# One transformer block with a routed feed-forward: three edits of the order of work

**Profiler page.** The page is one execution under the profiler, slowest core; times in us unless marked ns, Lnnn a source line. Parts: engine busy times, 40 slices in busy tenths (PEclk is TensorE's granted clock), DMA queues, the critical chain, the costliest instruction groups (busy, mean ns, idle before and its releaser), DMA issues.

```text
span 280.6 us, 5530 instructions
## 1 busy us (share of the span) xinstructions
PE 226.2 (81%) x1709; PEld 186.8 (67%) x1709; DVE 196.1 (70%) x566; ACT 123.0 (44%) x288; POOL 71.8 (26%) x90
## 2 busy tenths in 40 slices
PE   6988775978987997789778578996999999999600
PEld 2562454857865886567646347985999999999500
DVE  6564877575767789757876758978468777775366
ACT  4335622242653354526366435274134565555200
POOL 6021020011101111050100600453412544544472
PEclk9999999597999999979999977799599999999955
DMA  6999833764396004610703550211142343411093
GB/s 201 349 339 336 211 90 112 233 217 138 124 250 204 1 4 116 216 63 20 207 32 109 180 159 2 70 57 40 59 118 56 93 122 115 131 61 38 7 322 119
DMA packets 29973, 37.33 MB, mean 133 GB/s; under 512 B 4068, under 2 KB 24805, under 8 KB 29946
## 3 DMA queue, kind: packets, MB, share of 16 engines
q1 hardware_dynamic: 24234, 28.89, 34.8%
q0 software_dynamic: 1872, 4.23, 4.3%
q10 hardware_dynamic: 3840, 3.86, 4.2%
HBM read 16.60 MB, written 14.86 MB: 112 GB/s over the span
## 4 chain that ended last, share of the span: by engine, by line
PE 52%; DVE 23%; issue 7%; DMA 6%; ACT 4%; POOL 4%; SPq 4%; POOLq 0%; DVEq 0%; ACTq 0%
PE ST L1072 12%; PE Y L1072 6%; PE A L1072 5%; DVE rowmax L874 3%; PE SQ L1111 3%; PE SQ L1250 3%; SPq L434 3%; PE TB L1072 3%; PE Y L1125 3%; PE BB L1072 2%; DMA arena_hi<-m_lo 2%; PE ST L1092 2%; PE ST L1041 2%; DMA ysb<-in_wmod 1%; PE SQ L1107 1%
## 5 line engine op out<-in xcount | busy, mean ns | idle before, releaser
L874 DVE TENSOR_REDUCE rowmax<-SQ 128x2 f32<-128x256 f32 (+1 forms) x64 | 34.4, 551 | 16.1 <-PE SQ L1111 16.0
L599 ACT ACTIVATE PR<-ST 128x384 f32<-128x384 f32 x64 | 31.2, 492 | 30.1 <-PE ST L1092 24.2
L1111 PE MATMUL SQ<-arena_lo,arena_hi 126*128 126x256 f32 (+1 forms) x128 | 30.3, 324 | 0.0
L552 POOL DMA_INDIRECT ys<-V,target x23 | 22.4, 975 | 26.5 <-DVE target L1024 22.6
L1092 PE MATMUL ST<-arena_hi,arena_lo 128*128 128x256 f32 (+1 forms) x128 | 28.6, 307 | 0.0
L515 POOL DMA_INDIRECT xs<-rows,slot x16 | 16.2, 1010 | 40.3 <-DVE slot L841 36.7
L680 ACT ACTIVATE ra<-ST 128x176 f32<-128x176 f32 x39 | 12.4, 317 | 29.3 <-PE ST L1072 29.3
L1107 PE MATMUL SQ<-mask_b,ident_b 128*128 128x256 bf16 x64 | 19.1, 298 | 6.7 <-DVE rowmax L874 4.3
L527 POOL TENSOR_TENSOR ra<-ra,rb 128x256 f32<-128x256 f32 x8 | 7.8, 971 | 60.5 <-DVE rb L919 60.5
L1092 PEld LDWEIGHTS ST<-arena_hi,arena_lo 128*128 128x128 f32 x128 | 21.0, 206 | 1.1
L1111 PEld LDWEIGHTS SQ<-arena_lo,arena_hi 126*128 126x128 f32 x128 | 21.7, 212 | 0.0
(11 more groups left out here) (239 smaller groups left out, 666.8 us busy)
## 6 DMA issues: line engine op xcount, KB each, us to landing
wstage<-in_w SPq DMA_DIRECT2D x14, 352.0 KB
xs<-gb_bc SPq DMA_DIRECT2D x9, 520.0 KB, 9.1
xs<-gb_bc ACTq DMA_DIRECT2D x7, 520.0 KB, 4.2
PR<-xs SPq DMA_DIRECT2D x19, 130.0 KB, 2.1
arena_hi<-qk_hi SPq DMA_DIRECT2D x16, 128.0 KB, 3.0
arena_lo<-qk_hi SPq DMA_DIRECT2D x16, 128.0 KB, 2.9
spread<-mods SPq DMA_DIRECT2D x4, 384.0 KB, 4.2
wstage<-in_wmod SPq DMA_DIRECT2D x1, 1024.0 KB, 7.2
```

Of the source, the lines that this page charges most:

```text
L552: G.indirect_dma_start(out=ys[:, :], out_offset=bass.IndirectOffsetOnAxis(ap=target[:, j % XR:j % XR + 1], axis=0), in_=yrow[:, j % YR, :] ...
L599: nc.scalar.activation(PR[:, n % PSLOTS, :], ST[n % 2][:, 0:3 * P], ACT.Exp, scale=D ** -0.5)\
L874: VE.tensor_reduce(rowmax[:, t, col:col + 2], src, AX.X, ALU.max).then_inc(S["sq_free"], 1)
L1111: last = M(bk[:, e, 0:(t + 1) * P], unit(0, b, c)[0:Q_ROWS, at + t * P:at + (t + 1) * P], unit(1, b, c)[0:Q_ROWS, at:at + (t + 1) * P], st ...
```

**Old kernel.**

| what | value |
|---|---|
| time before, median of 3 | 282.6 us (281.33 to 284.82) |
| profiled execution | 282.42 us |
| its span in the trace | 280.6 us |
| TensorE matmuls busy | 226.2 us, 81% of the span |
| VectorE busy | 196.1 us, 70% |
| ScalarE busy | 123.0 us, 44% |
| GpSimd busy | 71.8 us, 26% |
| mean granted TensorE clock | 0.921 of full |

**Task.**

```
h = layernorm(x) * (1 + ca) + sa
q, k, v = split(h @ w_atten.T)           # 16 heads of 16, q and k rotated
y = softmax(causal(q @ k.T / 4)) @ v
x = x + ga * (y @ w_proj.T)
h = layernorm(x) * (1 + cb) + sb
probs = softmax(h @ gate_w.T)            # 8 experts, the best two are kept
for each token n and each kept expert e:
    y[n] += probs[n, e] * (silu(h[n] @ w1[e].T) * (h[n] @ w3[e].T)) @ w2[e].T
y = y + (silu(h @ sw1.T) * (h @ sw3.T)) @ sw2.T        # the shared expert
out = x + gb * y
```

**Modification.** The jobs start at step 65 instead of 68. The last group of values (group 15, of heads 60 to 63) is computed in step 64, where it was in step 65; the other groups keep their steps. In the second batch (b = 1, first step 16) send2 and send3 move from step 59 to step 63; the third batch's back "stats" is at step 61.

```diff
-BACK_SECOND = {**BACK_AT, "rank": 40, "send0": 41, "send1": 42, "send2": 43, "send3": 43}
+BACK_SECOND = {**BACK_AT, "rank": 40, "send0": 41, "send1": 42, "send2": 47, "send3": 47}
...
-JOBS = STEPS * B + 4
+JOBS = STEPS * B + 1
...
-                if step % GROUP == 1 and 0 <= step // GROUP - 1 < B * HEADS // GROUP:
-                    values(step // GROUP - 1)
+                group = B * HEADS // GROUP - 1 if step == B * HEADS else step // GROUP - 1
+                if (step % GROUP == 1 and 0 <= group < B * HEADS // GROUP - 1) or step == B * HEADS:
+                    values(group)
```

**Estimate beforehand.** Bound by the last batches' chain through TensorE, VectorE and GpSimd to ranking, scatters and row loads, with shared products as filler. 6 us won less 4.5 given back, about 1.5 to 2 gained: 280.6 us, range 276.8 to 284.4.

**After the run.** Run time went up by 0.92%.

The changed kernel takes 285.01 us (median of 37 runs, 281.83 to 288.63), the kernel before 282.03 us (37 runs, 279.79 to 285.54). The ratio is 1.0092, with a 95% interval of 1.0067 to 1.0117: slower by 0.9%, some 2.6 us. The ratio leaves disturbed executions out, which is why it is a little smaller than that of the two medians. The profiled execution took 283.7 us.

What follows compares the result with a forecast made beforehand.

Steps and rivals of the forecast that it cites:

- Two scatters moved away from in front of the third batch's inverse root: On GpSimd, second batch's scatters leave the third batch's root, freeing about 2.6 us; TensorE idled 3.32 us for its rows.
- the last values no longer stand behind that wait: On TensorE, the last values, 1.48 us, were to run before the wait for the third batch's rows.
- I count 6 won: Ahead of the last rank, 6 us won of about 11, since the products also delay the last batch's transposes.
- 11 us of idle time and lost clock: Ahead of the last rank: 4.4 us idle and some 4 us of clock from 160 to 180 us, plus the first idle stretch.
- the first idle stretch: TensorE's 3.32 us of idle time before the third batch's rows, counted into the about 11 us that could be won.
- Three products less behind the rank: Behind the last rank, less cover for scatters and row loads: TensorE waits about 4 us, then half clock; 4 to 5 us given back.
- The two added table loads on ScalarE: Two extra function-table loads on ScalarE, estimated from loads of 1.28 us: at most 2.6 us, mostly hidden.
- The way to the other side: Extra products before the last batch's transposes push its rank back the full 6 us, idle time stays: 285.5 us.

**Why the prediction was wrong.**

The forecast was 280.6 us, about 1.5 to 2 us gained; the kernel became slower by 0.9%, 285.01 us against 282.03. The main cause: TensorE works through its instructions in the order of the program (in the trace the first moved product, at 160.00, stands ahead of the third batch's gate, at 161.91, which comes one step later in the program), and three shared products put ahead of the last batch's ranking delay it. The scatters and row loads behind that ranking became what ends last, so that filler taken from behind it bought almost nothing. Counted inside the traces from the values of heads 56 to 59, the last rank came 3.57 us later, and the first expert's product followed it only 1.05 us sooner: 2.52 us lost. Another trace of the order of before has the rank 1.3 us later than this one, so the delay of the rank is 2.2 to 3.7 us, and its size is less firm than the loss itself.

The runs bear the cause out. The earlier jobs alone gave 1.0142, the other two edits alone 0.9969, and all three with one product moved in place of three 0.9995. A delay of the row loads alone, of about 2.0 us, cost nothing before the change (1.0011, interval 0.997 to 1.0052). In the changed kernel it gave 1.0172 in place of 1.0092; its interval, 1.009 to 1.0254, just takes in the latter, but in its trace TensorE waits 4.41 us for the rows.

Point by point:

- **Two scatters moved away from in front of the third batch's inverse root free about 2.6 us, and the last values no longer stand behind that wait.** Right in the place: TensorE's idle time ahead of the rows that need the root fell from 3.32 to 0.99 us. But that is no gain of its own. The values, computed one step earlier, now wait 1.23 us for ScalarE's probabilities, which the prediction put at nothing. With the jobs left where they were, another 1.45 us came back ahead of the gate, the distance from the values to the last rank was 33.24 us (33.27 and 34.60 in two traces of the order of before), and the whole was worth 0.3%, with an interval that reaches 1.
- **"I count 6 won" of 11 us of idle time and lost clock ahead of the last rank, which pays for the three products put there.** This is the step that failed. The products are 5.64 us of work, and the rank came 3.57 us later, so 2.1 us were won and not 6 (at most 3.4 against the other trace of the order of before). The prediction counted idle time as space for filler, but idle time from the values to the rank was 7.18 us before and 7.26 after. Much of it stood between two instructions of the back's own chain, which follow each other in TensorE's order with no product between them: 0.90 and 0.92 us before, 1.19 and 0.92 us after, for the same two waits on VectorE. The largest piece, 3.32 us ahead of the third batch's rows, came back in part in smaller ones, 1.23 us ahead of the values and 0.99 us ahead of the rows. What was won was clock, 0.95 for 0.85 over this distance. The 11 us were also nearer 10.5: the 4.4 us of idle time from 160 to 180 us hold 1.2 us of the first idle stretch.
- **Three products less behind the rank are 6 us of work, and 4 to 5 us of that are given back to a wait of about 4 us and the half clock behind it.** Nearly right: the wait was 3.91 us, the granted clock 0.50 from 200 to 210 us, and the stretch from the last rank to the first expert's product shrank by 1.05 us where the prediction's terms made it 1.5.
- **The two added table loads on ScalarE cost at most 2.6 us, mostly hidden.** Right as far as shown: they were in the trace, 1.28 us each, and TensorE waited for neither. Without them the kernel took 1.0121 of the time before (1.0058 to 1.0183), with them 1.0092.
- **The way to the other side, the last rank pushed back by the full 6 us while idle time stays, for 285.5 us.** The idle time did stay, and the last rank went back by 3.57 us of the 6. The mechanism was named rightly and held to be the less likely one. That its time is so near the measured 285.01 us is partly luck, since its 6 us were not reached.

The Trainium skill, page "Perfetto Trace Analysis", section "Optimization Strategies", says that where the matmul engine idles for others, the engines that block the critical path are the ones to optimize. The trace agrees as to who blocks: the idle time ahead of the rank was for the most part a wait for VectorE, and more matmuls did not shorten it (7.18 and 7.26 us). No run here made VectorE's part quicker.

Why the stretch between the last rank and the first scatter grew a little (4.24 us after, 3.90 us before) was not tried by itself.

**What to carry to other kernels.**

Before filler is moved into an idle stretch, look at which two instructions enclose each gap. On TensorE, which here followed the order of the program, filler fills a gap only if it is emitted inside it; emitted elsewhere it is added to the chain. Here 5.64 us of filler left the idle time where it was and put the chain's end back by 3.57 us, the rest being won in clock. Then take from the trace the slack of what waits at the far end (here the row load landed 3.6 us ahead of its use): filler moved from behind a chain's last step to ahead of it uses that slack up from both sides, by the delay of the chain and by the cover taken away. A delay put into one queue alone, in the kernel before, shows in one run whether the slack is there: here 2.0 us of the 3.6 were used at no cost.

**What the runs showed of the hardware.**

- Work on GpSimd that nothing depends on is not free for VectorE. Beside three 128x256 additions on GpSimd a VectorE cast of 128x8 took 0.61 us for 0.17, and an operation of 128x184 with two inputs took 0.64 us for 0.35. The kernel before became slower by 0.8% with them; the trace does not show that it was by these two. The Trainium skill, page "GPSIMD Engine Reference", section "8. Key points", states that GpSimd shares its SBUF interfaces with VectorE, with contention for VectorE instructions in a 2-port mode or with two SBUF inputs; the trace agrees for the operation with two inputs, and the cast, which has one, was lengthened too; its mode is not to be seen in the trace.
- A kernel with a clock that was higher on average where the change acted was slower all the same: 0.94 for 0.74 from 160 to 180 us. The granted clock tells how matmuls ran and not whether they were the ones to wait for.
